# A decoder layer on one core: other slots for all stages of a software-pipelined schedule, and slots of their own for the last half chunk

## The edit

No operation is added, removed or resized, and no wait, buffer or tile differs. The slot at which a stage stands changes, for the chunks in general (first number) and for the last half chunk (second number), on all five engines. Before, both numbers were the same in every call. Now most of the last half chunk's stages from the output product to the router stand 3 to 10 slots earlier than the common ones, its k swap and its LN3 scale later; the experts' index 0 to 8 stand at 67 to 78 for it and at 69 to 91 for the others. Of the diff the changed lines are shown, with the line behind them that tells which stage it is.

```diff
-        EXP_AT = [11, 27]
+        EXP_AT = [10, 27]
         EXP_SLOTS = 7
...
-        FFN_AT = [70, 71, 72, 74, 78, 84, 86, 87, 90]
-        LAST_FFN_AT = [70, 71, 72, 74, 78, 84, 86, 87, 90]
+        FFN_AT = [69, 70, 72, 76, 78, 84, 88, 90, 91]
+        LAST_FFN_AT = [67, 68, 69, 71, 71, 74, 75, 77, 78]
...
-        SUM_AT = 3
+        SUM_AT = 4
...
-                if (c := chunk_at(slot, -21, -21)) is not None:
+                if (c := chunk_at(slot, -19, -18)) is not None:
                     bank = take(("xb", c, 0), slot, 1.5)
...
-                if (c := chunk_at(slot, -22, -22)) is not None:
+                if (c := chunk_at(slot, -21, -22)) is not None:
                     bank = take(("xb", c, 1), slot, 3)
...
-                if (c := chunk_at(slot, -15, -15)) is not None:
+                if (c := chunk_at(slot, -16, -11)) is not None:
                     bank = take(("proj", c), slot, 1.5)
...
-                if (c := chunk_at(slot, -8, -8)) is not None:
+                if (c := chunk_at(slot, -10, -10)) is not None:
                     for h in range(HALVES):
...
-                for part, where in enumerate((5, 26, 26)):
+                for part, where in enumerate((5, 21, 13)):
...
                         bank = take(("z", c, sub), slot, 1)
...
-                if (c := chunk_at(slot, 29, 29)) is not None:
+                if (c := chunk_at(slot, 31, 9)) is not None:
                     bank = take(("ctxT", c), slot, 1)
...
-                if (c := chunk_at(slot, 30, 30)) is not None:
+                if (c := chunk_at(slot, 35, 35)) is not None:
                     bank = take(("k", c), slot, 1)
...
-                if (c := chunk_at(slot, 32, 32)) is not None:
+                if (c := chunk_at(slot, 36, 35)) is not None:
                     bank = take(("v", c), slot, 1)
...
-                for part, where in enumerate((19, 34, 34)):
+                for part, where in enumerate((31, 35, 31)):
...
                         bank = take(("yT", c, sub), slot, 1)
...
-                if (c := chunk_at(slot, 37, 37)) is not None:
+                if (c := chunk_at(slot, 36, 33)) is not None:
                     bank = take(("out", c), slot, 4.5)
...
-                if (c := chunk_at(slot, 41, 41)) is not None:
+                if (c := chunk_at(slot, 39, 36)) is not None:
                     bank = take(("x1T", c), slot, 1)
...
-                if (c := chunk_at(slot, 42, 42)) is not None:
+                if (c := chunk_at(slot, 43, 37)) is not None:
                     bank = take(("q", c), slot, 1)
...
-                if (c := chunk_at(slot, 50, 50)) is not None:
+                if (c := chunk_at(slot, 47, 45)) is not None:
                     bank = take(("score", c), slot, 1.5)
...
-                if (c := chunk_at(slot, 55, 55)) is not None:
+                if (c := chunk_at(slot, 54, 47)) is not None:
                     bank = take(("retout", c), slot, 4.5)
...
-                if (c := chunk_at(slot, 59, 59)) is not None:
+                if (c := chunk_at(slot, 60, 54)) is not None:
                     bank = take(("x2T", c), slot, 1)
...
-                if (c := chunk_at(slot, 62, 62)) is not None:
+                if (c := chunk_at(slot, 63, 56)) is not None:
                     bank = take(("router", c), slot, 1.5)
...
-                if (c := chunk_at(slot, 69, 69)) is not None:
+                if (c := chunk_at(slot, 68, 60)) is not None:
                     bank = take(("combT", c), slot, 1)
...
-                if (c := chunk_at(slot, -23, -23)) is not None:
+                if (c := chunk_at(slot, -21, -23)) is not None:
                     w.wait_ge(S["xT_mm"], at(c))
...
-                if (c := chunk_at(slot, -19, -19)) is not None:
+                if (c := chunk_at(slot, -20, -21)) is not None:
                     w.wait_ge(S["xb_mm"], at(c))
...
-                if (c := chunk_at(slot, -15, -15)) is not None:
+                if (c := chunk_at(slot, -12, -11)) is not None:
                     w.wait_ge(S["proj_mm"], at(c))
...
-                if (c := chunk_at(slot, 29, 29)) is not None:
+                if (c := chunk_at(slot, 32, 9)) is not None:
                     w.wait_ge(S["ctxT_mm"], at(c))
...
-                if (c := chunk_at(slot, 32, 32)) is not None:
+                if (c := chunk_at(slot, 34, 35)) is not None:
                     w.wait_ge(S["v_mm"], at(c))
...
-                if (c := chunk_at(slot, 31, 31)) is not None:
+                if (c := chunk_at(slot, 33, 36)) is not None:
                     w.wait_ge(S["k_mm"], at(c))
...
-                for part, where in enumerate((20, 33, 33)):
+                for part, where in enumerate((30, 33, 30)):
...
                         w.wait_ge(S["yT_mm"], subs_before(c) + sub + 1)
...
-                if (c := chunk_at(slot, 36, 36)) is not None:
+                if (c := chunk_at(slot, 36, 33)) is not None:
                     w.wait_ge(S["out_mm"], at(c))
...
-                if (c := chunk_at(slot, 40, 40)) is not None:
+                if (c := chunk_at(slot, 38, 35)) is not None:
                     normalise(bank_of["out", c][:, :], x1, LN1, c)
...
-                if (c := chunk_at(slot, 42, 42)) is not None:
+                if (c := chunk_at(slot, 39, 36)) is not None:
                     w.wait_ge(S["x1T_mm"], at(c))
...
-                if (c := chunk_at(slot, 42, 42)) is not None:
+                if (c := chunk_at(slot, 44, 37)) is not None:
                     w.wait_ge(S["q_mm"], at(c))
...
-                if (c := chunk_at(slot, 49, 49)) is not None:
+                if (c := chunk_at(slot, 51, 45)) is not None:
                     w.wait_ge(S["score_mm"], at(c))
...
-                if (c := chunk_at(slot, 55, 55)) is not None:
+                if (c := chunk_at(slot, 56, 49)) is not None:
                     w.wait_ge(S["retout_mm"], at(c))
...
-                if (c := chunk_at(slot, 56, 56)) is not None:
+                if (c := chunk_at(slot, 58, 51)) is not None:
                     normalise(bank_of["retout", c][:, :], x2, LN2, c)
...
-                if (c := chunk_at(slot, 60, 60)) is not None:
+                if (c := chunk_at(slot, 60, 54)) is not None:
                     w.wait_ge(S["x2T_mm"], at(c))
...
-                if (c := chunk_at(slot, 68, 68)) is not None:
+                if (c := chunk_at(slot, 68, 61)) is not None:
                     w.wait_ge(S["combT_mm"], at(c))
...
-                if (c := chunk_at(slot, 96, 96)) is not None:
+                if (c := chunk_at(slot, 96, 84)) is not None:
                     w.wait_ge(S["down_mm"], at(c, PAIRS, TILES))
...
-                if (c := chunk_at(slot, 98, 98)) is not None:
+                if (c := chunk_at(slot, 103, 86)) is not None:
                     normalise(down_bank[:, :], y_out[c % 2], LN3, c)
...
-                if (c := chunk_at(slot, -18, -18)) is not None:
+                if (c := chunk_at(slot, -18, -12)) is not None:
                     w.wait_ge(S["conv_tap"], at(c, 2, 3))
...
-                for part, where in enumerate((4, 24, 24)):
+                for part, where in enumerate((4, 21, 17)):
...
                         w.wait_ge(S["z_mm"], subs_before(c) + sub + 1)
...
-                if (c := chunk_at(slot, 65, 65)) is not None:
+                if (c := chunk_at(slot, 65, 56)) is not None:
                     w.wait_ge(S["router"], at(c, 12, ROUTER))
...
-                for part, where in enumerate((18, 34, 34)):
+                for part, where in enumerate((19, 34, 25)):
...
                         w.wait_ge(S["y"], steps_before(c) + SUB_STEPS * (sub + 1))
...
-                if (c := chunk_at(slot, -18, -18)) is not None:
+                if (c := chunk_at(slot, -20, -18)) is not None:
                     tap(c, 1)
...
-                if (c := chunk_at(slot, -18, -18)) is not None:
+                if (c := chunk_at(slot, -17, -18)) is not None:
                     tap(c, 2)
...
-                if (c := chunk_at(slot, 66, 66)) is not None:
+                if (c := chunk_at(slot, 66, 57)) is not None:
...
                     w.wait_ge(S["router_mm"], at(c))
...
-                if (c := chunk_at(slot, 67, 67)) is not None:
+                if (c := chunk_at(slot, 66, 57)) is not None:
...
                     w.wait_ge(S["router"], at(c, 5, ROUTER))
...
-                if (c := chunk_at(slot, 67, 67)) is not None:
+                if (c := chunk_at(slot, 66, 57)) is not None:
...
                     w.wait_ge(S["router"], at(c, 11, ROUTER))
...
-                if (c := chunk_at(slot, 67, 67)) is not None:
+                if (c := chunk_at(slot, 67, 59)) is not None:
...
                     w.wait_ge(S["top_exp"], at(c))
...
-                if (c := chunk_at(slot, 38, 38)) is not None:
+                if (c := chunk_at(slot, 37, 32)) is not None:
                     norm_scale(LN1, c)
...
```

(28 more changed lines are left out.)

## The program it belongs to

```python
# Mamba: D_INNER 256, D_STATE 16, D_CONV 4, DT_RANK 8
x_b, z = jnp.split(x @ W_in, 2, axis=-1)
xc = _silu(conv_b + sum(xpad[:, k:k + Tlen, :] * conv_w[:, k]))
delta_raw, B_in, C_in = xc @ W_xproj                  # 8 + 16 + 16 columns
delta = jax.nn.softplus(delta_raw @ W_dt + b_dt)
A_bar = jnp.exp(delta[..., None] * A)
Bx = delta[..., None] * B_in[:, :, None, :] * xc[..., None]
h = a_t * h + bx_t                                    # over 64 steps
y_t = jnp.einsum('bds,bs->bd', h, c_t) + D_param * xc_t
x = _layernorm(x + (y * _silu(z)) @ W_out)
# retention: q and k rotated and scaled by position
retention = jnp.einsum('bqd,bkd->bqk', q, k) * mask
x = _layernorm(x + jnp.einsum('bqk,bkv->bqv', retention, v))
# experts: EXPERT_DIM 64, 16 experts, top 2
topk_scores, topk_idx = jax.lax.top_k(logits + router_bias, 2)
combine = softmax of the two scores at topk_idx, else 0
hidden = jax.nn.silu(gate_all) * up_all
out = jnp.einsum('nk,nkd->nd', combine, down_all) + shared expert
x = _layernorm(x + out)
```

## Where the time went without the edit

| what | value |
|---|---|
| time, median of 3 (lowest, highest) | 1277.82 us (1274.02, 1278.21) |
| the profiled execution's time | 1271.0 us |
| its span | 1269.2 us |
| its mean granted PE clock | 0.947 |
| PE, DVE busy | 1096.1 us (86%), 1104.1 us (87%) |
| ACT, POOL busy | 964.7 us (76%), 992.5 us (78%) |

### One profiled run, no edit

One profiled execution on the slowest core, in us unless ns is written; L12 is line 12 of the kernel. 1 busy time (PEld: TensorE's weight loads), 2 busy tenths in 40 slices (PEclk: granted clock), 3 DMA queues, 4 the chain that ended last, 5 costly groups with the idle time before them and its releaser, 6 DMA issues. The chain is left out here.

```text
span 1269.2 us, 18433 instructions
## 1 busy us (share of the span) xinstructions
PE 1096.1 (86%) x6049; PEld 776.1 (61%) x6049; DVE 1104.1 (87%) x1086; ACT 964.7 (76%) x2260; POOL 992.5 (78%) x623
## 2 busy tenths in 40 slices
PE   5567878989899898989989898998989898898886
PEld 2454655666666666665756666566666766666655
DVE  2999999999899998999999998999999899999322
ACT  6577686888778787887878788787878878786243
POOL 0577796979789796979879796987979698797643
PEclk9688999999999999999999998999999899998898
DMA  7434344444445454444545453454454355443121
GB/s 185 153 141 143 142 154 177 159 160 158 176 151 174 161 181 143 162 160 151 184 151 184 143 184 134 163 184 156 169 179 156 130 189 170 151 161 135 43 84 47
DMA packets 84113, 194.51 MB, mean 153 GB/s; under 512 B 17289, under 2 KB 47937, under 8 KB 67633
## 3 DMA queue, kind: packets, MB, share of 16 engines
q1 hardware_dynamic: 84016, 193.33, 44.2%
HBM read 179.14 MB, written 5.77 MB: 146 GB/s over the span
## 5 line engine op out<-in xcount | busy, mean ns | idle before, releaser
L871 POOL TENSOR_TENSOR read<-state,bc_all 128x1024 f32<-128x1024 f32 x256 | 605.3, 2364 | 207.5 <-DVE state L820 204.4
L820 DVE TENSOR_TENSOR_SCAN state<-decay,drive_bank 128x1024 f32<-128x1024 f32 x256 | 584.8, 2284 | 18.2 <-DVE drive_bank L719 1.4
L679 ACT ACTIVATE decay<-delta,a_neg 128x252 f32<-128x252 f32 x1024 | 423.5, 495 | 0.6
L286 PE MATMUL y_bank<-ident,read 128*128 128x128 f32 x2048 | 292.7, 289 | 73.5 <-POOL read L871 73.1
L286 PEld LDWEIGHTS y_bank<-ident,read 128*128 128x128 f32 x2048 | 247.0, 149 | 132.1 <-POOL read L871 124.9
L719 DVE TENSOR_TENSOR drive_bank<-dx_bank,bc_all 128x1024 f32<-128x1024 f32 x256 | 314.8, 1230 | 14.7 <-DMA bc_all<-bc_dram 3.8
L914 POOL TENSOR_TENSOR hid<-gu,comb_all 128x512 f32<-128x512 f32 (+1 forms) x136 | 165.2, 1215 | 28.3 <-DVE gu L835 13.0
L655 ACT ACTIVATE silu<-bank 128x512 f32<-128x512 f32 (+1 forms) x153 | 87.4, 572 | 98.5 <-PE bank L282 97.2
L835 DVE TENSOR_TENSOR gu<-silu,bank 128x512 f32<-128x512 f32 (+1 forms) x136 | 88.4, 650 | 77.6 <-PE bank L282 49.1
L282 PE MATMUL bank<-x2T,up_w 128*128 128x512 f32 (+1 forms) x272 | 142.3, 605 | 15.1 <-DVE gu L835 9.4
L282 PEld LDWEIGHTS down_bank<-down_w,hid 128*128 128x128 f32 x1024 | 129.9, 196 | 33.4 <-issue 25.0
(11 more groups left out here) (125 smaller groups left out, 1543.8 us busy)
## 6 DMA issues: line engine op xcount, KB each, us to landing
bc_all<-bc_dram SPq DMA_DIRECT2D x128, 1024.0 KB, 4.8
comb_all<-comb_dram SPq DMA_DIRECT2D x240, 128.0 KB, 4.6
x_in<-in_x_dram SPq DMA_DIRECT2D x15, 256.0 KB, 5.2
ctx_in<-in_ctx_dram SPq DMA_DIRECT2D x15, 256.0 KB, 5.5
k_pair<-k_pair SPq DMA_DIRECT2D x30, 128.0 KB, 2.1
q_pair<-q_pair SPq DMA_DIRECT2D x30, 128.0 KB, 2.0
out_dram<-y_out SPq DMA_DIRECT2D x15, 256.0 KB, 2.3
comb_all<-comb_dram SPq DMA_DIRECT2D x32, 64.0 KB, 2.9
```

Of the source, the lines that this page charges most:

```text
L286: return e.matmul(out, in_, identity[0:n, 0:n], is_transpose=True, start=start, stop=stop, skip_group_check=True)
L679: done = e.activation(seqs(decay_t[j % DECAYS][:, i, h, :])[:, :, 1:T], seqs(delta[c % 2][:, h, sub * SUB:(sub + 1) * SUB])[:, :, 1:T], AC ...
L820: e.tensor_tensor_scan(flat(state_t[j % STATE_BUFS][:, :, :, :]), flat(decay_t[j % DECAYS][:, :, :, :]), flat(drive_bank[:, :, :, :]), 0.0 ...
L871: e.tensor_tensor(read_t[j % READS][:, :, :, :], state_t[j % STATE_BUFS][:, :, :, :], bc_all[group % BC_BUFS][:, 1, PAIR * i:PAIR * (i + 1 ...
```

## Forecast, written ahead of the run

The prediction took VectorE (DVE) to bound the kernel in the middle. From 1277.8 us it subtracted 8 us for the tail and 3 us for the middle, giving 1267 us, range 1250 to 1280.

## Measured

| | before | after |
|---|---|---|
| time, median (lowest, highest) | 1277.9 us (1274.0, 1278.2) | 1239.9 us (1239.3, 1242.6) |
| the profiled execution's time, its span | 1271.0, 1269.2 us | 1242.6, 1240.8 us |
| mean granted PE clock | 0.947 | 0.958 |

What follows compares the result with a forecast made beforehand.

Steps and rivals of the forecast that it cites:

- The middle: Where one half's recurrence follows the other: half of 20 us DVE waits in ten chunks might go, 15 us; taken as 3.
- The tail: Last half chunk's router, store and first loads overlap the previous chunk's expert stages: 11.4 - 5 + 2, about 8 us gain.
- The other side: New positions cost DVE 1 us more per chunk, 16 us against the tail's 8: 1286 us; chance of slower 0.16.

## Looking back

### Why the prediction had the direction right and the size wrong

**The cause of the outcome.** The change moved stages in the engines' in-order programs. It gains in two places, and a kernel with all its common places but none of its own for the last half chunk parts them: that one took 1252.4 us, between 1274.0 (before, timed beside it) and 1239.9 (after). So the larger share, 21.5 us by the medians (ratio 0.9814, 0.9786 to 0.9843), is the common places', which let DVE, the engine that sets the pace, get through chunks 5 to 14 in 71.7 to 72.1 us each instead of 72.5 to 74.3; and some 12.6 us are the last half chunk's, whose router and experts now run beside the last full chunk's experts. (They make 34.1 us and not 38, as the kernel before took 1277.9 us beside the changed kernel.)

**The middle, forecast 3 us, measured 21.5.** This step failed. The prediction read 12.4 us of DVE waits for the up matmul and 7.6 us for silu in ten chunks, reckoned that half of them might go (15 us over the whole kernel), and then took 3 us, because other places in the order looked tight. No row priced that tightness, and the whole kernel did not show it: in the trace the time from the first scan's start to the last one's end fell by 16.8 us with the common places alone. The step also counted waits only, and took DVE's busy time as given because no operation was added or removed. That was its second fault, as the gain has two parts.

The first part is long steps (a step is the time from one scan of DVE to the next, 16 to a full chunk). Five full chunks of the kernel before had one of 5.9 us instead of 4.5, about 7 us in all; there PE ran the sum y and the matmul z at the 1.2 GHz level ahead of the last experts' gate and up, and DVE's gu, which needs both, waited 1.72 us instead of 0.27. An experiment shows that z's place makes them: with only z moved out of PE's queue there, that step took 4.1 us in every chunk. The clock did not fall there any more either, so how much of the long step is the clock's is read from the trace alone. And the time fell only to 1269.7 us (ratio 0.9971, 0.9941 to 1.0001), since a step ahead of it grew to 6.4 to 7.6 us in four chunks: the move had also given the matmuls behind the router another PSUM bank, for which PE waited up to 2.1 us. The longest wait for the up matmul that the prediction quoted, 1.7 us against a mean of 12.4/19 = 0.65, was the mark of those uneven chunks and was not followed up.

The second part, 0.7 to 0.8 us in each full chunk, is not in the waits that the profile lists. In a chunk without a long step DVE's waits at gu were 1.5 us before and 1.6 after, while its busy time for the same 65 instructions fell from 68.2 to 67.6 us, as 26 of them and not 20 start some 0.08 us before the one ahead has ended. Over ten chunks, 13.2 us shorter in all, the busy time fell by 5.8 us, the waits at gu by 5.2 and idle stretches of less than 0.15 us by 2.2. This is read from the two traces; no experiment parts it by stage.

**The tail, forecast 8 us, measured 12.6 (10.9 in the traces).** The mechanism was right. In the kernel before, PE waited 4.0 us for comb (the router's weights) after the last full chunk's down matmuls, and the router's chain ran with little beside it; after, the last half chunk's router runs while that chunk's experts still do, and the store of combT is issued before they end. For the stretch from those down matmuls to the end the sum was 11.4 idle less 5 kept plus 2 from the clock, 8.4; it measured 27.5 less 18.8 = 8.7 us, between the kernel with common places only and after: 3.4 us less busy PE, at a mean clock of 0.97 instead of 0.85, and 5.3 us less idle. What was mis-sized is the stretch ahead of it, from the last scan to those down matmuls, for which no gain was reckoned: 59.7 us became 57.5.

**The other side, 1286 us by 1 us more on DVE per chunk,** did not come about, but for a part of the places that price was too low. With the new places of the experts, z and dt (and three moves that they need) the kernel took 1495.1 us, with all the other common places but these 1368.8 us. With only the transpose of ctx, k and v and their copies put back in the changed kernel it took 1297.6 us: PE then waited up to 2.8 us for ACT's copy of ctxT ahead of the last sums of y, and DVE's y_gated up to 3.8 us for those sums; where the clock stayed at 2.4 GHz behind PE's wait the router's step took 10.1 to 10.5 us, elsewhere 11.8 to 13.3, and 8.7 in the changed kernel.

**The range.** It ended at 1250 us and missed. Both terms were taken lower than the rows allowed, the middle's 3 for 15; had the middle been given the 15 us that the waits allowed, the sum would have been about 1255. The profiled execution of before, 1271.0 us, also stood at the low end of that kernel's runs (20 of them lay between 1270.8 and 1280.1 us, while those of the kernel with the common places lay between 1251.4 and 1253.9). That the runs differ by how many of their chunks have a long step is likely but only argued: only profiled executions show steps.

**What stays open.** Which of the some 50 common moves carry the middle's gain was not found, and the runs suggest that the question has no such answer: the subsets tried alone gave from 0.3% of gain to 17% of loss. A place decides both what a stage queues behind and which of the three banks it takes, and no run was built to part the two, so what of the gains and losses is order and what is banks stays open. The idle stretch of PE at the router, filled alone, brought no gain: filled with 16 transposes that nothing uses, PE's wait there fell from 2.15 to 0.31 us and the clock there stayed high, but it fell some 10 us later, and the kernel took 1282.8 us (ratio 1.0072, 1.0044 to 1.0099), and with z moved as well 1269.9 us, as with z alone. The Trainium skill ("Perfetto Trace Analysis", section "Matmul Optimizations") says: "The matmul engine dynamically scales power based on utilization, so it's important that matmuls execute back-to-back in batches." The trace agrees that the clock is low behind PE's waits (0.76 over the 7 us at the router before), but it does not agree that closing such a gap pays by itself: PE has time to spare over a chunk that DVE sets, and the gap opened again at its next wait, 2.93 us instead of 1.4.

### What to carry to other kernels

When each engine runs a fixed list, read the waits of the engine that sets the pace one cycle at a time and not only as totals: a longest wait far above the mean names a cycle in which something in the queue ahead was slow. Place the work that feeds the pacing engine so that nothing which it does not need stands just ahead of it in any queue, look at the busy time of that engine as well as at its waits, since how closely its instructions follow one another can change with no wait listed, check which buffer each moved stage gets, and judge a set of places as a whole, since subsets of a good set were 0.3% faster to 17% slower here. What ends the program is a cycle of its own and deserves places of its own.

### What the runs showed of the hardware

- PE's clock fell to 1.2 GHz behind waits as short as 0.63 us (before, in chunks 6 and 8, about 58 us into the chunk; the same wait of 0.63 us stood in chunks 9, 11, 12 and 14, where the clock did not fall), and in the changed kernel once in each of the chunks 5 to 14, 51 to 52 us into it, behind waits of 0.74 to 0.80 us. What stood in the queue right behind went with what it cost: 1.45 us of one step before (5.93 less 4.48), and after no step above 5.4 us in those chunks but the router's; in chunk 4 of after, where the clock was low for twice as long, one of 6.5 us.
- Filling one wait of PE with 1.9 us of matmuls moved the low clock by about 10 us and did not remove it: in the traces the mean granted clock was 0.950 with the fill and 0.947 without it.
- A DVE instruction can start some 0.08 us before the record of the one ahead of it ends: in the changed kernel a hid of 0.68 us started at 643.77 us and the scan behind it at 644.36. In a full chunk of 65 DVE instructions such overlaps made 1.7 us before and 2.2 us after.
